# Second dense layer of a graph kernel: by column chunk instead of by pass, three row blocks per load

### What does this kernel compute?

```python
def _weighted_neighbor_mean(x, src, dst, w):
    msgs = x[dst] * w[:, None]
    agg = jax.ops.segment_sum(msgs, src, num_segments=num_nodes)
    wsum = jax.ops.segment_sum(w, src, num_segments=num_nodes)
    return agg / jnp.maximum(wsum, EPS_WSUM)[:, None]

def _sage_layer(x, src, dst, w, W, b):
    neigh = _weighted_neighbor_mean(x, src, dst, w)
    h = jnp.concatenate([x, neigh], axis=1)
    return jax.nn.relu(h @ W.T + b)
...
h = _sage_layer(x, src, dst, edge_weight, W1, b1)
h = _sage_layer(h, src, dst, edge_weight, W2, b2)
L0 = h / jnp.maximum(jnp.linalg.norm(h, axis=1, keepdims=True), EPS_NORM)
...
for b in range(weight.shape[0]):
    msg = msg + hsrc @ weight[b] * coef[:, b][:, None]
L1 = relu(segment_sum(msg * norm, dst) + bias_param)
...
x = _layernorm(x + L0)
x = _layernorm(x + L1)
```

### What was edited?

The second layer no longer goes by passes. It takes one chunk of columns at a time over all 49 row blocks, in bank `c % 4`; a load brings three row blocks of one chunk (17 loads per chunk, the last with one row block). Every product now advances the semaphore that counts products. The linear part of chunk c - 1 stands behind the fourth product of chunk c, the finishing of layer one's last three chunks stands among the products of chunk 0 (`finishing(3, k)`), and the store of chunk c - 2 stands ahead of the loads of chunk c. VectorE scales and finishes chunk by chunk.

```diff
--- before.py
+++ after.py
@@ -51,6 +51,9 @@
 PASS_CHUNKS = [range(0, 4), range(4, 7), range(7, 10), range(10, 13)]
 CHUNK_OF = [c for c, (at, nb, bank) in enumerate(CHUNKS) for j in range(nb)]
 COLS_MAX = 13 * P
+
+TRIPLES = [(k, min(3, NBLK - k)) for k in range(0, NBLK, 3)]
+L0_ROWS = len(PASSES) * NBLK
 
 SEPT = 7
 NSEPT = NBLK // SEPT
@@ -313,19 +316,36 @@
             for j in range(3):
                 sp.wait_ge(s_st[j], 16 * len(range(j, NWIN // BATCH, 3)))
             sp.wait_ge(s_bmm, NWIN // GROUP)
-            for l in range(2):
-                for p, (at, sizes, bank0) in enumerate(PASSES):
-                    width = sum(sizes) * P
-                    for k in range(NBLK):
-                        n = (l * 4 + p) * NBLK + k
-                        if n >= 4:
-                            sp.wait_ge(s_dmm, n - 3)
-                            sp.wait_ge(s_acc, min(n - 3, 4 * NBLK))
-                        sp.dma_start(AB[n % 4][:, 0:width], A_rows[k * P:(k + 1) * P, at * P:at * P + width]).then_inc(s_ld[n % 4], 16)
-
-            for c, at, nb in normal_chunks():
+            for p, (at, sizes, bank0) in enumerate(PASSES):
+                width = sum(sizes) * P
+                for k in range(NBLK):
+                    n = p * NBLK + k
+                    if n >= 4:
+                        sp.wait_ge(s_dmm, n - 3)
+                        sp.wait_ge(s_acc, n - 3)
+                    sp.dma_start(AB[n % 4][:, 0:width], A_rows[k * P:(k + 1) * P, at * P:at * P + width]).then_inc(s_ld[n % 4], 16)
+
+            def x1_stored(c):
+
+                at, nb, b = CHUNKS[c]
                 sp.wait_ge(s_ln, c + 1)
                 sp.dma_start(rows(x1_d, at, nb), X[:, at:at + nb, :]).then_inc(s_x1, 16)
+
+            for c, (at, nb, b) in enumerate(CHUNKS):
+                if c >= 2:
+                    x1_stored(c - 2)
+                for i, (k, nk) in enumerate(TRIPLES):
+                    n = c * len(TRIPLES) + i
+                    if n >= 4:
+                        before, j = divmod(n - 4, len(TRIPLES))
+                        sp.wait_ge(s_dmm, L0_ROWS + before * NBLK + sum(TRIPLES[j]))
+                    else:
+                        sp.wait_ge(s_dmm, L0_ROWS - 3 + n)
+                        sp.wait_ge(s_acc, L0_ROWS - 3 + n)
+                    sp.dma_start(AB[n % 4][:, 0:nk * nb * P].rearrange("p (j c) -> p j c", j=nk),
+                                 A_rows[k * P:(k + nk) * P, at * P:(at + nb) * P].rearrange("(j p) c -> p j c", p=P)).then_inc(s_ld[n % 4], 16)
+            x1_stored(len(CHUNKS) - 2)
+            x1_stored(len(CHUNKS) - 1)
 
             for c, at, nb in normal_chunks():
                 sp.wait_ge(s_ln, len(CHUNKS) + c + 1)
@@ -470,7 +490,7 @@
                 act.wait_ge(s_node, len(CHUNKS) + c + 1)
                 if c >= 2:
                     act.wait_ge(s_y, c - 1)
-                nc.scalar.activation(HR[h][:, 0:n], bank(b, n), ACT.Relu).then_inc(s_relu, 1)
+                nc.scalar.activation(HR[h][:, 0:n], bank(c % 4, n), ACT.Relu).then_inc(s_relu, 1)
                 act.wait_ge(s_relu, c + 1)
                 act.sem_inc(s_go_act, 1)
                 for j in range(nb):
@@ -600,6 +620,8 @@
             def linear(l, c):
 
                 at, nb, b = CHUNKS[c]
+                if l:
+                    b = c % 4
                 pe.wait_ge(s_ng, l * len(CHUNKS) + c + 1)
                 if l:
                     pe.wait_ge(s_h1T, len(CHUNKS))
@@ -612,37 +634,50 @@
                     nc.tensor.matmul(bank(7, nb * P), WT_sb[:, 0, :], XT[:, cols(at, nb)], start=True, stop=False)
                     nc.tensor.matmul(bank(7, nb * P), WT_sb[:, 1, :], NT[c % 2][:, 0:nb * P], start=False, stop=True).then_inc(s_hT, 1)
 
-            for l in range(2):
-                for p, (at, sizes, bank0) in enumerate(PASSES):
-                    before = (l, p - 1) if p else (l - 1, 3)
-                    for k in range(NBLK):
-                        n = (l * 4 + p) * NBLK + k
-                        pe.wait_ge(s_ld[n % 4], 16 * (n // 4 + 1))
-                        if k == 0 and l * 4 + p >= 2:
-
-                            done = sum(len(PASS_CHUNKS[j % 4]) for j in range(l * 4 + p - 1))
-                            if done <= len(CHUNKS):
-                                pe.wait_ge(s_h1, done)
-                            else:
-                                pe.wait_ge(s_relu, done - len(CHUNKS))
-                        if l and p == 0:
+            def finishing(p, k):
+
+                todo = list(PASS_CHUNKS[p])
+                if k % 4 == 1 and k // 4 < len(todo):
+                    weight_sums(todo[k // 4])
+                if k % 4 == 0 and 1 <= k // 4 <= len(todo):
+                    linear(0, todo[k // 4 - 1])
+
+            for p, (at, sizes, bank0) in enumerate(PASSES):
+                for k in range(NBLK):
+                    n = p * NBLK + k
+                    pe.wait_ge(s_ld[n % 4], 16 * (n // 4 + 1))
+                    if k == 0 and p >= 2:
+                        pe.wait_ge(s_h1, PASS_CHUNKS[p - 2][-1] + 1)
+                    off = 0
+                    for c, nb in enumerate(sizes):
+                        last = nc.tensor.matmul(bank(bank0 + c, nb * P), X[:, k, :], AB[n % 4][:, off:off + nb * P],
+                                                start=(k == 0), stop=(k == NBLK - 1))
+                        off += nb * P
+                    last.then_inc(s_dmm, 1)
+                    if p == 0 and k % 3 == 2 and k // 3 < TBLK:
+                        x_transposed(k // 3)
+                    if p:
+                        finishing(p - 1, k)
+
+            for c, (at, nb, b) in enumerate(CHUNKS):
+                if c >= 4:
+                    pe.wait_ge(s_relu, c - 3)
+                else:
+                    pe.wait_ge(s_h1, PASS_CHUNKS[2][-1] + 1)
+                for i, (k0, nk) in enumerate(TRIPLES):
+                    n = L0_ROWS + c * len(TRIPLES) + i
+                    pe.wait_ge(s_ld[n % 4], 16 * (n // 4 + 1))
+                    for j in range(nk):
+                        k = k0 + j
+                        if c == 0:
                             pe.wait_ge(s_h1, CHUNK_OF[k] + 1)
-                        off = 0
-                        for c, nb in enumerate(sizes):
-                            last = nc.tensor.matmul(bank(bank0 + c, nb * P), (X, H1)[l][:, k, :], AB[n % 4][:, off:off + nb * P],
-                                                    start=(k == 0), stop=(k == NBLK - 1))
-                            off += nb * P
-                        last.then_inc(s_dmm, 1)
-                        if l == 0 and p == 0 and k % 3 == 2 and k // 3 < TBLK:
-                            x_transposed(k // 3)
-                        if before[0] >= 0:
-                            todo = list(PASS_CHUNKS[before[1]])
-                            if before[0] == 0 and k % 4 == 1 and k // 4 < len(todo):
-                                weight_sums(todo[k // 4])
-                            if k % 4 == 0 and 1 <= k // 4 <= len(todo):
-                                linear(before[0], todo[k // 4 - 1])
-            for c in PASS_CHUNKS[3]:
-                linear(1, c)
+                        nc.tensor.matmul(bank(c % 4, nb * P), H1[:, k, :], AB[n % 4][:, j * nb * P:(j + 1) * nb * P],
+                                         start=(k == 0), stop=(k == NBLK - 1)).then_inc(s_dmm, 1)
+                        if c == 0:
+                            finishing(3, k)
+                        elif k == 3:
+                            linear(1, c - 1)
+            linear(1, len(CHUNKS) - 1)
 
             def relations(s):
                 pe.wait_ge(s_rel, s + 1)
@@ -844,8 +879,11 @@
                 if m >= 2:
                     dve.wait_ge(s_node, m - 1)
                     dve.wait_ge(s_hT, min(m - 1, len(CHUNKS)))
-                dve.wait_ge(s_dmm, (l * 4 + [p for p in range(4) if c in PASS_CHUNKS[p]][0] + 1) * NBLK)
-                nc.vector.tensor_tensor(NT[c % 2][:, 0:n], bank(b, n), RWB[:, cols(at, nb)], ALU.mult).then_inc(s_ng, 1)
+                if l:
+                    dve.wait_ge(s_dmm, L0_ROWS + (c + 1) * NBLK)
+                else:
+                    dve.wait_ge(s_dmm, ([p for p in range(4) if c in PASS_CHUNKS[p]][0] + 1) * NBLK)
+                nc.vector.tensor_tensor(NT[c % 2][:, 0:n], bank(c % 4 if l else b, n), RWB[:, cols(at, nb)], ALU.mult).then_inc(s_ng, 1)
 
             def stats(h, at, nb, count):
 
@@ -889,11 +927,9 @@
                         scaled(0, todo[k // 4])
             for c in PASS_CHUNKS[3]:
                 scaled(0, c)
-            for p in range(4):
-                for c in PASS_CHUNKS[p]:
-                    scaled(1, c)
-                for c in PASS_CHUNKS[p]:
-                    finished(c)
+            for c in range(len(CHUNKS)):
+                scaled(1, c)
+                finished(c)
 
             def spread(t, n):
```

### What did one profiled run look like?

One profiled execution on the slowest core, in us unless ns is written; L12 is line 12 of the kernel. 1 busy time (PEld: TensorE's weight loads), 2 busy tenths in 40 slices (PEclk: granted clock), 3 DMA queues, 4 the chain that ended last, 5 costly groups with the idle time before them and its releaser, 6 DMA issues.

```text
span 4548.3 us, 45694 instructions
## 1 busy us (share of the span) xinstructions
PE 3068.1 (67%) x15623; PEld 2254.2 (50%) x15623; DVE 2149.2 (47%) x3672; ACT 1254.2 (28%) x3392; POOL 1878.9 (41%) x1634
## 2 busy tenths in 40 slices
PE   4888888879999999999454444444444444444443
PEld 4777777765544455444244444444444444444442
DVE  8999999986666611001232222222222222222225
ACT  6999999970000000000111111111111111111111
POOL 4133573200000000000466666666666666666660
PEclk7999999999999999999677777777777777777776
DMA  6666666668778878888211111111111111111111
GB/s 187 168 176 176 176 173 177 175 191 290 245 251 288 270 252 268 283 294 272 75 47 46 46 47 46 46 47 46 46 46 46 47 46 46 47 46 46 46 46 36
DMA packets 448477, 602.90 MB, mean 133 GB/s; under 512 B 36109, under 2 KB 369843, under 8 KB 448243
## 3 DMA queue, kind: packets, MB, share of 16 engines
q1 hardware_dynamic: 395667, 490.50, 34.9%
q0 software_dynamic: 52576, 109.42, 9.5%
HBM read 432.82 MB, written 166.96 MB: 132 GB/s over the span
## 4 chain that ended last, share of the span: by engine, by line
PE 38%; another core or an unknown queue 28%; DVE 22%; issue 7%; ACT 5%; DMA 0%; POOL 0%; DVEq 0%; ACTq 0%; SPq 0%; POOLq 0%
PE PS L632 23%; PE PS L679 9%; DVE arena L801 8%; DVE arena L799 7%; ACT arena L498 4%; DVE arena L805 3%; PE PS L671 2%; PE PS L609 1%; PE PS L607 1%; PE PS L571 0%; DVE arena L739 0%; PE PS L608 0%; DVE bn L853 0%; DVE X L860 0%
## 5 line engine op out<-in xcount | busy, mean ns | idle before, releaser
L386 POOL DMA_INDIRECT arena<-x_table,rec x1568 | 1490.3, 950 | 2110.5 <-DMA x_table<-X 1355.7
L679 PE MATMUL PS<-arena,Wr 128*128 128x256 f32 x1568 | 580.3, 550 | 618.3 <-ACT arena L498 618.3
L922 DVE TENSOR_TENSOR arena<-PS,arena 128x512 f32<-128x512 f32 x392 | 243.3, 683 | 1396.4 <-remote 1277.3
L571 PE MATMUL PS<-arena 128*98 128x128 f32 x6272 | 779.6, 278 | 157.0 <-issue 92.7
L571 PEld LDWEIGHTS PS<-arena 128*98 128x98 f32 x6272 | 704.7, 166 | 229.1 <-issue 127.9
L679 PEld LDWEIGHTS PS<-arena,Wr 128*128 128x128 f32 x1568 | 444.0, 291 | 739.9 <-ACT arena L498 642.8
L498 ACT ACTIVATE arena<-PS 128x512 f32<-128x512 f32 x392 | 213.6, 598 | 1972.0 <-remote 1282.3
L431 ACT ACTIVATE arena<-arena 128x98 f32<-128x98 f32 x1764 | 554.7, 373 | 62.1 <-DVE arena L799 58.5
L632 PE MATMUL PS<-arena,X 128*128 128x512 f32 (+1 forms) x1274 | 523.5, 570 | 11.0 <-DMA arena<-adjacency 11.0
L632 PE MATMUL PS<-arena,H 128*128 128x512 f32 (+1 forms) x1274 | 519.2, 568 | 0.0
L366 POOL DMA_INDIRECT arena<-edge_records,idx x25 | 343.4, 13735 | 419.8 <-PE PS L542 394.2
(11 more groups left out here) (127 smaller groups left out, 1372.4 us busy)
## 6 DMA issues: line engine op xcount, KB each, us to landing
arena<-adjacency SPq DMA_DIRECT2D x294, 768.0 KB, 4.2
adjacency<-arena SPq DMA_DIRECT2D x196, 784.0 KB
arena<-adjacency SPq DMA_DIRECT2D x98, 832.0 KB, 4.4
arena<-x_table,rec POOLq DMA_INDIRECT x1568
x_table<-X SPq DMA_DIRECT2D x10, 256.0 KB, 4.2
edge_records<-H SPq DMA_DIRECT2D x1, 2304.0 KB
out<-X SPq DMA_DIRECT2D x9, 256.0 KB
arena<-in_dst SPq DMA_DIRECT2D x1, 774.0 KB
```

Source lines behind the costliest of these rows:

```text
L386: pool.indirect_dma_start(G[:, t % 32, :], None, x1_d, bass.IndirectOffsetOnAxis(ap=SRC[:, t:t + 1], axis=0)).then_inc(s_gath[q % 8], 16)
L571: last = nc.tensor.matmul(bank(g % 5, P, j * P)[0:M1, :], S1[:, r, :], S2[:, r, :], start=True, stop=True)
L679: last = nc.tensor.matmul(bank(4 + s % 2, RING * SPAN), Wr[:, b, :], UB[s % 2][:, b, :, :].rearrange("p t j -> p (t j)"), start=(b == 0), ...
```

### What were the times without the change?

| | before |
|---|---|
| time, median of 3 | 4549.77 us (4548.67 to 4551.2) |
| the profiled execution's own time | 4550.07 us |
| its span | 4548.3 us |
| TensorE busy | 3068.1 us (67%) |
| VectorE / ScalarE / GpSimd busy | 2149.2 / 1254.2 / 1878.9 us |
| products of a dense layer (L632), first / second | 523.5 / 519.2 us |
| gathers of the message stage (L386), 1568 | 1490.3 us busy |

### What happened to the run time?

Slower: a run takes 0.51% more time than it did.

The kernel after takes 4574.39 us (median of 8, 4567.8 to 4578.16), the kernel before on the same chip 4549.84 us (median of 8, 4546.24 to 4553.56): a ratio of 1.0051, 95% interval 1.004 to 1.0062. The change makes the kernel 0.5% slower. The profiled spans are 4568.8 and 4548.3 us, 20.5 us apart; the medians are 24.6 us apart.

The account below looks back on a forecast made before the run. The prediction took the second dense layer to be bound by TensorE. Its terms, -13.5 (tail) + 8.6 (linear parts) + 6.7 (waits), summed to +1.8 us, with loads hidden: 4551.5 us, in practice no change, range 4545 to 4590.

Parts of the forecast that it names:

- The shorter tail: Second layer's last product to first gather, 30.0 us before: one chunk finished there instead of three, so 13.5 us go.
- The linear parts of two more chunks in TensorE's stream: Second layer: linear parts of two other chunks, 4.3 us each, now stand in TensorE's stream; 8.6 us come back.
- Three waits for VectorE: Finishing layer one's last three chunks in the second layer: TensorE waits 2.2 us for VectorE, three times, 6.7 us.
- The loads with short runs: Second layer's loads, runs cut from 6 KB to 2 KB: 2.5 to 2.6 us each, with slack up to about 2.75.
- the way to a slower kernel that the prediction priced: Second layer's loads: at 3.0 us each, 221 would add about 50 us, giving 4600 us; chance of slower overall 0.31.

Follow-up runs that it names:

- the three other runs by chunk: The kernel after with the finishing spread out (4566.63 us); that with linear parts three products earlier (4580.73 us); the first with all stores behind the loads (4568.24 us).
- the second series of runs: The four follow-up runs, each with its own edit, beside 25 runs of the unedited kernel before, whose median was 4566.48 us.

### Why the time lay in the forecast range although one term of the sum was wrong

**The main cause of the loss is three waits of TensorE and the clock that falls behind them: 21.7 of the 23.1 us by which the stretch from the second layer's first product to the first gather grew.** Layer one's last three chunks of columns are finished during the second layer's first products: TensorE forms a chunk's weight sums, VectorE scales the chunk, TensorE applies the linear layer (the chunk's linear part). In the change this happens under a chunk with one product per row block, so only three products (2.6 us) lie between the weight sums and the linear part, while VectorE needs 4.8 us for the bound, the reciprocal and the scaling. TensorE stands still three times for 2.32 us (7.0 us), and each time its clock falls from 2.4 to 1.2 GHz for most of the linear part that follows, another 14.7 us: the stretch took 53.3 us (1597.32 to 1650.63), and its 13 products, three sums and three linear parts take 31.6 us at full clock (13 x 0.86, 3 x 0.86 and 3 x 5.93). With the finishing spread out, seven products under VectorE's work instead of three and the linear parts eight products apart instead of four, the loss was gone: 4566.63 us beside 4566.48 us for the kernel before in the same series, at a granted clock of 1.00. With the linear parts three products earlier again, at the same distance from each other, TensorE waited 1.46 us three times, the clock fell behind two of the waits, and the stretch was 11.1 us longer.

- *The shorter tail, with one chunk finished behind the last product instead of three, forecast at -13.5 us:* right in kind and nearly in size. It measured -12.2 us (30.0 to 17.8 us); the missing 1.3 us are a fall of the clock inside the last linear part, behind a wait of 0.89 us. In the run with the finishing spread out the clock held there, and the tail was 16.4 us, so -13.6.
- *The linear parts of two more chunks in TensorE's stream, forecast at +8.6 us:* right. A chunk of 512 columns comes round every 46.28 us, 42.26 of them products, so a linear part adds 4.02 us to the stream, and two of them 8.0.
- *Three waits for VectorE, forecast at +6.7 us:* the waits are right (2.32 us each, 7.0 in all), and this is the step that failed. The term was priced as idle time alone, +6.7 us, and measured 21.7. The work behind each wait runs at half the clock for a time, and that cost twice as much as the waiting. That it follows from the wait and not from the new layout was shown on the kernel before: with its own linear parts moved forward until TensorE waited 2.10 us three times, it lost 21.4 us (19.7 of them in this stretch of its trace), of which the waits are 6.3. The Trainium skill, in "TensorE: Matmul & The Clock Gate", section "Part 1: The HAM clock gate", says that a gate sets TensorE's clock to the full or to half the rate by how busy the engine has been recently. The trace agrees on the two rates: the linear part's pair of matmuls with 512 columns took 1.12 us at a granted clock of 1.00 in the kernel before, and 2.08 us behind the waits after the change.
- *The loads with short runs, forecast to stay hidden:* right for chunks 4 to 12, of 512 columns, which had no wait for a load behind the start of chunk 4, and wrong for chunks 1 to 3, of 384 columns, which the prediction did not price apart: it took every load as 768 KB in runs of 2 KB, and theirs are 576 KB in runs of 1.5 KB. They lost about 4.5 us: 110.0 us (1688.50 to 1798.51) for 286 passes (two per product) at 0.325 us, 8 at 0.431 us and three linear parts of 3.1 us, which make 105.5. With all stores moved behind the loads the stretch was only 0.7 us shorter, so the stores are not the main part of it. A load of 576 KB feeds TensorE for 1.95 us, one of 768 KB for 2.59 us, and with four buffers a load has to land within three of those times:

```profile
L345 SPq DMA_DIRECT2D arena<-adjacency x49: 332/360/360, 1690.1 to 1789.4; - x49
...
DMA to landing us min/median/max: 3.5/5.2/7.3
```

```profile
L345 SPq DMA_DIRECT2D arena<-adjacency x110: 332/360/360, 1852.0 to 2147.6; - x110
...
DMA to landing us min/median/max: 2.8/4.4/6.4
```

These are the loads of the kernel after, first those between 1690 and 1790 us (384 columns, with the first three of chunk 4), then those between 1850 and 2150 us (512 columns); the three numbers behind the count are what one issue takes in ns. Three times 1.95 us is 5.8 us, and landings took up to 7.3; three times 2.59 us is 7.8 us, and landings took 6.4 at most. The waits gather where a chunk ends, for the last load of a chunk has one row block, which feeds TensorE for 0.65 us only. The load for the first product of the next chunk then has 2 x 1.95 + 0.65 = 4.6 us to land: ahead of chunk 3 it took 4.9 us and TensorE waited 0.55 us, ahead of chunk 4 it took 5.9 us and TensorE waited 1.34 us. In the three other runs by chunk the longest wait for a load, or the second longest, stands ahead of chunk 4 too (1.43, 1.50 and 0.61 us). That the time to land, and not the rate, is the limit fits these rows but was not tried by itself.

The sum with measured terms: -12.2 (tail) + 8.0 (two linear parts) + 7.0 (waits) + 14.7 (clock) + 4.5 (loads) = +22.0 us, against 23.1 us measured in this stretch; 1.1 us has no name. Without the waits and any fall of the clock, the tail at its -13.6 us, it is -1.1 us, and the run without them was 0.1 us shorter than before in the same stretch. So without the three waits the change is neutral: what it takes from the tail it gives back as linear parts in TensorE's stream and as waits for the loads of the narrow chunks. The forecast of 4551.5 us was 23 us short of the 4574.39 measured. That the time still lies inside the range of 4545 to 4590 us is luck: the way to a slower kernel that the prediction priced was loads with short runs that cost more, and what came instead was the fall of the clock, which it does not mention. The loss of 0.5% is small, but clear of the noise (ratio 1.004 to 1.0062), and it lies on the side of slower where in practice no change was forecast.

### What carries over to other kernels?

A wait put into TensorE's stream is to be priced not only at its own length but also with the work behind it at half the clock: here 2.3 us of waiting cost about 7 us. Behind waits of 2.10 and 2.32 us the clock fell six times of six, behind shorter ones not always. When tiles get narrower, recount how many products lie under every helper chain that was placed by product number; the distance that was 8.4 us before was 2.6 us after. The same holds for the last, shorter load of a chunk: it comes round once per chunk, and the loads behind it have less time to land. And work taken out of a serial tail is only gained where it doesn't move into the stream of the engine that bounds the stage.

### What was not expected of the hardware?

- The clock fell behind waits of 2.32 us (three of three in the kernel after), and with waits of 1.46 us behind two of three, with the same instructions around them. A wait of 1.34 us for a load, among products of the same layer, left the clock at 1.00. A wait of 0.89 us ahead of the last linear part of the layer was followed by a fall in the kernel after, and in the same place of the five other traces the linear part behind it ran at full speed. No single length of a wait separates them.
- After a fall the clock was back some 10 us later in the kernel after (from about 1607 to 1617 us), and some 7 us later with the waits of 1.46 us (from about 1609 to 1616 us), while TensorE went on working.
- The kernel before took 17 us more in the second series of runs (4566.48 us) than in the first (4549.84 us). The four traces of the second series are 18 to 20 us longer behind the first gather than the two of the first, in other versions of the kernel; why stays open.
